# A state-space stage run as one stream of groups instead of two groups side by side

**Profile.** How to read it: one execution, slowest core, us unless ns; L and a number is a source line. 1 busy time by engine, 2 the same in 40 slices (tenths; PEclk the granted TensorE clock), 3 DMA queues, 4 the chain that set the end, 5 groups by cost and what they waited for, 6 DMA issues and landing times.

```text
span 2713.7 us, 49578 instructions
## 1 busy us (share of the span) xinstructions
PE 2251.3 (83%) x15964; PEld 1721.3 (63%) x15988; DVE 1529.7 (56%) x6018; ACT 1207.6 (45%) x3308; POOL 861.6 (32%) x1068
## 2 busy tenths in 40 slices
PE   4877677776999899999999898999968888499990
PEld 3666565665677576777777675556745656388880
DVE  4755655555899733333344374444736665466665
ACT  3733333333899711111111184455837776234330
POOL 1122222221111023332333420001114767566661
PEclk9978878888999988888888899999979998699995
DMA  6290000001000000000000100000000000122216
GB/s 185 102 412 2 0 0 0 0 0 39 17 15 15 9 0 1 0 0 0 0 0 0 65 0 1 0 0 1 0 1 18 28 30 32 48 71 71 71 51 186
DMA packets 57570, 99.74 MB, mean 37 GB/s; under 512 B 6462, under 2 KB 41284, under 8 KB 57088
## 3 DMA queue, kind: packets, MB, share of 16 engines
q1 hardware_dynamic: 45056, 70.62, 7.5%
q0 software_dynamic: 12416, 27.89, 3.4%
HBM read 42.36 MB, written 58.20 MB: 37 GB/s over the span
## 4 chain that ended last, share of the span: by engine, by line
PE 65%; DVE 11%; issue 9%; ACT 6%; POOL 5%; DMA 3%; DVEq 0%; ACTq 0%; SPq 0%; POOLq 0%
PE ps L1137 14%; PE ps L2031 6%; PE ps L2040 4%; PE ps L1110 3%; PE ps L1103 2%; DVE A L630 2%; PE ps L464 2%; ACT A L901 2%; PE ps L365 2%; PE ps L382 2%; DMA x<-x_dram 2%; DVE xn L291 1%; PE ps L367 1%; PE ps L358 1%; PE ps L502 1%
## 5 line engine op out<-in xcount | busy, mean ns | idle before, releaser
L1215 POOL TENSOR_TENSOR B<-B 128x512 f32<-128x512 f32 (+2 forms) x192 | 158.4, 825 | 314.8 <-DVE B L1169 303.5
L276 POOL TENSOR_TENSOR vare<-moments,small 128x4 f32<-128x4 f32 x112 | 22.6, 201 | 714.9 <-DVE moments L271 714.7
L1137 PE MATMUL ps<-big_rounded,A_rounded 128*128 128x512 f32 x512 | 206.6, 403 | 0.0
L2107 POOL DMA_INDIRECT y<-late x160 | 158.4, 990 | 99.1 <-ACT late L2068 60.0
L1169 DVE TENSOR_TENSOR B<-ps,gsm 128x512 f32<-128x512 f32 x128 | 81.6, 684 | 177.8 <-PE ps L1137 177.8
L330 ACT ACTIVATE xnt<-ps 128x512 f32<-128x512 f32 x32 | 19.1, 597 | 359.6 <-PE ps L321 359.6
L901 ACT ACTIVATE A<-A,row 128x128 f32<-128x128 f32 x512 | 161.0, 393 | 15.0 <-DVE row L959 13.6
L1137 PE MATMUL ps<-big_rounded,odd_and_o_rounded 128*128 128x512 f32 x512 | 163.2, 400 | 0.0
L2031 PE MATMUL ps<-B_rounded 128*114 128x512 f32 (+1 forms) x480 | 158.2, 411 | 3.2 <-DVE B_rounded L2180 1.6
L2198 DVE TENSOR_TENSOR A<-ps,C 114x512 f32<-114x512 f32 (+1 forms) x120 | 82.5, 688 | 103.8 <-ACT C L2062 103.8
L305 ACT ACTIVATE xn<-x,shift,rstd 128x128 f32 (+1 forms) x256 | 104.8, 483 | 63.8 <-DVE shift L297 63.8
(11 more groups left out here) (409 smaller groups left out, 6135.6 us busy)
## 6 DMA issues: line engine op xcount, KB each, us to landing
rows<-late SPq DMA_DIRECT2D x1, 34056.0 KB, 87.7
A<-y SPq DMA_DIRECT2D x16, 512.0 KB, 6.2
big<-big_dram SPq DMA_DIRECT2D x1, 4264.0 KB, 13.0
C<-adj_dram SPq DMA_DIRECT2D x16, 256.0 KB, 2.8
out_dram<-x SPq DMA_DIRECT2D x8, 512.0 KB, 3.7
small<-small_dram SPq DMA_DIRECT2D x1, 4017.5 KB, 12.0
y<-late POOLq DMA_INDIRECT x160
big<-down_dram SPq DMA_DIRECT2D x1, 2048.0 KB, 7.8
```

What stands on the lines that cost most here:

```text
L1137: ins = pe_.matmul(PS[g][(2, 0)[e % 2] + b][:, :], h, w[:, j * 2 * W + b * W:j * 2 * W + (b + 1) * W], start=j == 0 and n == 0, stop=j == ...
L1215: pool_.tensor_tensor(t[:, 0:half], t[:, 0:half], t[:, half:2 * half], ALU.add)\
L2107: pool.indirect_dma_start(y_dram, bass.IndirectOffsetOnAxis(ap=where, axis=0), y_out[b % 4][:, q * C:(q + 1) * C], None, bounds_check=2 * ...
```

**Starting point.**

- time, median of 3 runs (lowest to highest): 2714.36 us (2709.65 to 2714.47)
- the profiled execution: own time, span: 2715.45 us, 2713.7 us
- granted TensorE clock, mean over the span: 0.906
- busy: TensorE, its weight loads, VectorE, ScalarE, GpSimd: 2251.3, 1721.3, 1529.7, 1207.6, 861.6 us
- chain of waits, share of the span by engine: PE 65%, DVE 11%, issue 9%, ACT 6%, POOL 5%, DMA 3%

**Computes.**

```python
zxbcdt = x @ W_in
z, xBC, dt = split(zxbcdt, [256, 256 + 384])
conv = conv_b + sum(xp[:, k:k + L, :] * conv_w[:, k] for k in range(4))
xBC = silu(conv)
xh, Bmat, Cmat = split(xBC, [256, 256 + 64])
dt = softplus(dt + dt_bias)
Lmat = exp(segsum(dt * -exp(A_log)))                # 4 heads, 128 x 128, lower triangle
Y_diag = einsum('bcln,bcsn,bhcls,bcshp->bclhp', Cc, Bc, Lmat, xdt)
Y = (Y_diag + xh * D) * silu(z)
Y = Y * rsqrt(mean(Y * Y) + EPS) * norm_w
return (Y @ W_out) @ W_lin + b_lin
```

**Change tried.** The stage becomes a planned one. The eight PSUM banks are given out by purpose and shared by both groups: one for the transposed input and dt, one for z and the transposed x, one for C times B, one for the decay matrices, two for the convolution, two for y and what follows. Each step has a semaphore that counts it over all groups, each step waits for the last reader of its bank and of its tiles, and steps on several banks are split in halves or in single graphs. The multiply of the layer norm goes from VectorE (`ln_apply`) to ScalarE (`ln_scale`). The arithmetic stays. The core of the diff, in which a step that is only shown in part has its old body:

```diff
-PLANNED = (0, 4, 5, 6, 7)
-SHIFTED = (0, 4, 5, 6)
+PLANNED = (0, 1, 4, 5, 6, 7)
+SHIFTED = (0, 1, 4, 5, 6)
...
+        SSM_IN, SSM_MID, SSM_CB, SSM_SEG = PS[0][2], PS[0][3], PS[1][0], PS[1][1]
+        SSM_CONV, SSM_LATE = PS[0][0:2], PS[1][2:4]
...
+            def xnT(pe, i, g):
...
+                if g or not first(i):
+                    pe.wait_ge(sem["ssm_dtx"], nth_group(i, g, 2, -1))
...
+            def conv1(pe, i, g):
+                pe.wait_ge(sem["xnt_ready"], upto(PH_SSM, i, g))
+                if g or not first(i):
+                    pe.wait_ge(sem["ssm_sh2"], nth_group(i, g, 3, 0))
+                pe_.matmul(SSM_CONV[1 - g][:, :], slot(s("in_xbc"), 1), xnt[g][:, :], start=True, stop=True).then_inc(sem["ssm_conv"], 1)
+
+            def conv2(pe, i, g):
+                pe.wait_ge(sem["ssm_sh0"], nth_group(i, g, 3, 3))
+                pe_.matmul(SSM_CONV[g][:, :], slot(s("in_xbc"), 2), xnt[g][:, :], start=True, stop=True).then_inc(sem["ssm_conv"], 1)
...
+            def z0(pe, i, g):
+                pe.wait_ge(sem["xnt_ready"], upto(PH_SSM, i, g))
+                if g or not first(i):
+                    pe.wait_ge(sem["ssm_xd"], nth_group(i, g, 2, 0))
+                for e in (0, 1):
...
+            def xt0(pe, i, g):
+                pe.wait_ge(sem["ssm_silux"], nth_group(i, g, 1, 1))
+                pe.wait_ge(sem["ssm_gz"], nth_group(i, g, 2, 2))
...
+            def z1(pe, i, g):
+                pe.wait_ge(sem["ssm_gz"], nth_group(i, g, 2, 1))
...
+            def seg1(pe, i, g):
+                pe.wait_ge(sem["ssm_tri"], nth_group(i, g, 4, 2))
+                pe.wait_ge(sem["ssm_dec"], nth_group(i, g, 4, 1))
...
+            def y0(pe, i, g):
+                pe.wait_ge(sem["ssm_m"], nth_group(i, g, 4, 2))
+                pe.wait_ge(sem["ssm_xd"], nth_group(i, g, 2, 1))
+                if g or not first(i):
+                    pe.wait_ge(sem["ssm_ytc"], nth_group(i, g, 2, 0))
+                for e in (0, 1):
...
+            def y1(pe, i, g):
+                pe.wait_ge(sem["ssm_m"], nth_group(i, g, 4, 4))
+                pe.wait_ge(sem["ssm_xd"], nth_group(i, g, 2, 2))
+                if g or not first(i):
+                    pe.wait_ge(sem["x_new"], x_before(PH_SSM, i, g) + 1)
+                for e in (2, 3):
...
+            def yt0(pe, i, g):
+                pe.wait_ge(sem["ssm_yg"], nth_group(i, g, 2, 2))
...
+            def o(pe, i, g):
+                pe.wait_ge(sem["ssm_ytc"], nth_group(i, g, 2, 2))
...
+                    "sq": sq, "ytc0": ytc0, "ytc1": ytc1, "apply": lambda a, i, g: ln_scale(a, PH_SSM, i, g)}
...
-        SSM_WAY = ("D1.0 D.3 P.5 D.6 P0 T.5 A.7 T1.5 A1.5 D0 D0 A.2 A.2 D1.0 D.1 D.1 D1.0 P1.0 D1.0 A1.2 D1.2 T.9 A1.2 D1.2 T1.4 D1.2 "
-                   "T.6 T.6 A.6 A.6 T.6 D.5 A.6 D.5 T.6 D.5 A.6 D.5 T3.0 D1.2 A.5 T1.0 P.5 A1.2 T1.0 D.8")
+        SSM_PLAN = ("rstd:0.00 stats:5.46 mom:8.55 shift:9.40 xb:15.79 apply:18.23 xnT:19.82 xcp:24.09 dt:27.56 "
+                    "dtx:27.80 z0:28.10 dta:29.22 tz0:30.21 conv0:30.62 gz0:30.95 dte:31.19 sh01:32.83 z1:33.17 "
+                    "tap0:33.57 tz1:34.45 dtl:34.60 tri0:34.78 sh02:36.66 sh03:37.36 dts:37.84 gz1:38.48 conv1:38.56 "
+                    "conv2:39.42 da:39.96 tap1:40.17 sh11:40.70 tri1:40.74 sh12:41.16 tap2:41.34 sh13:41.59 "
+                    "tri2:42.84 sh21:43.08 seg0:43.35 sh22:43.48 tanhx:43.73 tri3:43.91 silux:44.02 xt0:44.68 "
+                    "dec0:45.88 tanhb:45.91 seg1:46.72 sh23:46.78 xt1:47.64 xd0:48.39 silub:48.68 xd1:49.26 cb:50.00 "
+                    "dec1:51.25 seg2:51.31 m0:51.89 seg3:52.40 dec2:52.51 m1:53.81 m2:54.25 m3:54.34 dec3:55.43 "
+                    "y0:58.04 yg0:59.86 y1:63.56 sq:68.86 yt0:70.06 yg1:70.70 ytc0:73.69 yt1:74.14 rms:75.57 "
+                    "ytc1:76.13 o:80.38 upd:84.53 ")
+        SSM_EVERY = 22.27
```

More of the change, by code:

```diff
@@ L310, in xn_transpose @@
             before = g + 1 - NG
-            if k in (1, 3) and first(i):
+            if k == 3 and first(i):
                 pe.wait_ge(sem["x_new"], x_phase_done(k))
-            elif k == 1 or first(i):
+            elif first(i):
                 pe.wait_ge(sem["x_new"], x_before(k, i, g))
@@ L470, in z_in @@
-            def z_in(pe, i, g):
-                pe.wait_ge(turn("ssm_taps", g), step_at(i, 3, 2))
-                for e in range(GRAPHS):
[L473 to L479, removed]
+            def xnT(pe, i, g):
+                if first(i) and g == 0:
+                    pe.wait_ge(sem["x_new"], x_phase_done(PH_SSM))
+                pe.wait_ge(sem["xn_ready"], upto(PH_SSM, i, g))
+                if g or not first(i):
+                    pe.wait_ge(sem["ssm_dtx"], nth_group(i, g, 2, -1))
+                for e in range(GRAPHS):
+                    ins = pe_.transpose(slot(SSM_IN, e), xn[g][:, e, :], s("ident"))
+                ins.then_inc(sem["xnt_psum"], 1)
@@ new lines, in z1, with xt1 @@
+            def z1(pe, i, g):
+                pe.wait_ge(sem["ssm_gz"], nth_group(i, g, 2, 1))
+                for e in (2, 3):
+                    ins = pe_.matmul(SSM_MID[:, e % 2 * 256:e % 2 * 256 + 256], slot(xnt[g], e), s("in_z"), start=True, stop=True)
+                ins.then_inc(sem["ssm_z"], 1)
+            def xt1(pe, i, g):
+                pe.wait_ge(sem["ssm_xd"], nth_group(i, g, 2, 1))
+                for e in (2, 3):
+                    for j in range(2):
+                        ins = pe_.transpose(slot(SSM_MID, e % 2 * 2 + j), A[g][:, j * W + e * N:j * W + (e + 1) * N], s("ident"))
+                ins.then_inc(sem["ssm_xt"], 1)
@@ new lines, in cb, with seg0 @@
+            def cb(pe, i, g):
+                pe.wait_ge(sem["ssm_silub"], nth_group(i, g, 1, 1))
+                if g or not first(i):
+                    pe.wait_ge(sem["ssm_m"], nth_group(i, g, 4, 0))
+                for e in range(GRAPHS):
+                    ins = pe_.matmul(slot(SSM_CB, e), Cc[g][0:S0, e * N:(e + 1) * N], Cc[g][0:S0, W + e * N:W + (e + 1) * N],
+                                     start=True, stop=True)
+                ins.then_inc(sem["ssm_cb"], 1)
+            def seg0(pe, i, g):
+                pe.wait_ge(sem["ssm_tri"], nth_group(i, g, 4, 1))
+                if g or not first(i):
+                    pe.wait_ge(sem["ssm_dec"], nth_group(i, g, 4, 0))
+                for h in range(H0):
+                    pe_.matmul(slot(SSM_SEG, h), tri_d[g][:, (0 * H0 + h) * N:(0 * H0 + h + 1) * N], s("upto"), start=h == 0, stop=False)
+                pe_.matmul(SSM_SEG[:, :].rearrange("p (h n) -> p h n", h=H0), ident_bf[:, :],
+                           past_bf[:, :].unsqueeze(1).to_broadcast([128, H0, N]), start=False, stop=True).then_inc(sem["ssm_seg"], 1)
@@ new lines, in seg1 @@
+            def seg1(pe, i, g):
+                pe.wait_ge(sem["ssm_tri"], nth_group(i, g, 4, 2))
+                pe.wait_ge(sem["ssm_dec"], nth_group(i, g, 4, 1))
+                for h in range(H0):
+                    pe_.matmul(slot(SSM_SEG, h), tri_d[g][:, (1 * H0 + h) * N:(1 * H0 + h + 1) * N], s("upto"), start=h == 0, stop=False)
+                pe_.matmul(SSM_SEG[:, :].rearrange("p (h n) -> p h n", h=H0), ident_bf[:, :],
+                           past_bf[:, :].unsqueeze(1).to_broadcast([128, H0, N]), start=False, stop=True).then_inc(sem["ssm_seg"], 1)
@@ new lines, in seg2 @@
+            def seg2(pe, i, g):
+                pe.wait_ge(sem["ssm_tri"], nth_group(i, g, 4, 3))
+                pe.wait_ge(sem["ssm_dec"], nth_group(i, g, 4, 2))
+                for h in range(H0):
+                    pe_.matmul(slot(SSM_SEG, h), tri_d[g][:, (2 * H0 + h) * N:(2 * H0 + h + 1) * N], s("upto"), start=h == 0, stop=False)
+                pe_.matmul(SSM_SEG[:, :].rearrange("p (h n) -> p h n", h=H0), ident_bf[:, :],
+                           past_bf[:, :].unsqueeze(1).to_broadcast([128, H0, N]), start=False, stop=True).then_inc(sem["ssm_seg"], 1)
@@ new lines, in seg3 @@
+            def seg3(pe, i, g):
+                pe.wait_ge(sem["ssm_tri"], nth_group(i, g, 4, 4))
+                pe.wait_ge(sem["ssm_dec"], nth_group(i, g, 4, 3))
+                for h in range(H0):
+                    pe_.matmul(slot(SSM_SEG, h), tri_d[g][:, (3 * H0 + h) * N:(3 * H0 + h + 1) * N], s("upto"), start=h == 0, stop=False)
+                pe_.matmul(SSM_SEG[:, :].rearrange("p (h n) -> p h n", h=H0), ident_bf[:, :],
+                           past_bf[:, :].unsqueeze(1).to_broadcast([128, H0, N]), start=False, stop=True).then_inc(sem["ssm_seg"], 1)
@@ new lines, in y0 @@
+            def y0(pe, i, g):
+                pe.wait_ge(sem["ssm_m"], nth_group(i, g, 4, 2))
+                pe.wait_ge(sem["ssm_xd"], nth_group(i, g, 2, 1))
+                if g or not first(i):
+                    pe.wait_ge(sem["ssm_ytc"], nth_group(i, g, 2, 0))
+                for e in (0, 1):
+                    o = e % 2 * 256
+                    for j in range(2):
```

(171 more changed lines are left out.)

263 lines of the change are left out of this document (145 added, 118 removed).

**Predicted.** TensorE was taken to become the limit: 15 intervals of 23.5 us plus about 60 us for the last group make a 412 us stage against 534, 122 us less, so 2592 us, between 2555 and 2650.

**Effect.** Faster: a run takes 4.5% less time than it did.

| | before | after |
|---|---|---|
| time, median (lowest to highest, runs) | 2712.01 us (2704.31 to 2714.47, 4) | 2589.24 us (2584.53 to 2590.63, 4) |
| ratio, with its 95% interval | | 0.9549 (0.9525 to 0.9573) |
| profiled execution: span, granted clock | 2713.7 us, 0.906 | 2586.0 us, 0.922 |
| state-space stage: first convolution product to the attention's first | 138.8 to 673.1 us | 137.9 to 543.0 us |
| between groups in the stage | 33.2 us (half of 66.5) | 23.83 us |

The stage became 129.2 us shorter (534.3 to 405.1) and the span 127.7 us, so nothing but the stage has to be explained. The medians lie 122.8 us apart, as the profiled execution of before, 2715.45 us, was 3.4 us above its median. An iteration of before took 66.5 us: the copy of the first group's transposed input (L330) starts at 137.02 us in the first iteration and at 602.39 us in the eighth.

What follows compares the result with a forecast made beforehand.

Steps and rivals of the forecast that it cites:

- The main cause: State-space stage: groups as one stream, half an iteration apart, so one group's VectorE taps run under another's matmuls; 122 us less.
- The distance between groups: State-space stage: 23.5 us between groups against 33.5 before, from TensorE's work of about 23 plus half a microsecond of waits.
- TensorE's own time: State-space stage: 20.3 us of TensorE work for a group at full clock, about 23 at a clock near 0.88.
- half a microsecond for that and other waits: State-space stage: half a microsecond a group for y's second half waiting on the previous group's update, and for other waits.
- The loop named as the remaining limit: State-space stage: second half of y waits for the previous group's update, which waits for its own transposes, copies and product.
- the added table loads: State-space stage, ScalarE: one more pair of table loads for two groups, within a rise to about 15 us a group.
- The end of the stage: State-space stage's end: one whole group of about 60 us that nothing hides, estimated from the 67 us a pair took.
- The norm on ScalarE: State-space stage: the normalisation's multiply moves to ScalarE; VectorE falls to some 17.6 us a group, ScalarE rises to about 15.
- an order that interlocks at 1.57 times its plan's distance: State-space stage: fixed orders interlock, 35 us a group, stage 585, kernel about 2765 us; chance of slower 0.04.
- The ratios of two other planned stages: Other streamed stages ran at 16.0 and 18.9 us between groups against planned 17.41 and 21.98, so the plan's 22.27 fits.

**Why the forecast time was met, and which of its steps were off.**

**The main cause.** The forecast said that running the groups as one stream makes the waiting on VectorE disappear under other groups' matmuls. That is shown. In the kernel before TensorE was idle 9.2 us and busy 23.5 us for a group, after the change 2.4 and 21.6 us. With banks, counts, split steps and the norm on ScalarE all as in the change, but an order that mixes the steps of two groups instead of four, the kernel took 2694.23 us; with four, 2589.24. So 105 of the 123 us come from the depth of the mixture: for each group TensorE was idle 6.6 us with two groups mixed and 2.4 us with four, and the same matmuls took 24.7 and 21.6 us, at a granted clock of 0.86 and 0.96. The other 18 us are what all the rest brings at the depth of before. Moving the norm's multiply alone in the old kernel brought 17 us, but in another order, so what the banks by purpose, the counts and the split steps bring by themselves was not measured. They are what lets four groups stand in the order at all, since with four banks to a group the eight banks hold only two groups. Staggering the two groups of the old kernel without them made it 90 us slower, 2800.31 us: TensorE's idle time stayed (110.7 and 112.2 us in six iterations), but the same matmuls took 339.0 instead of 282.4 us, at a clock of 0.75 instead of 0.85.

**The distance between groups: 23.5 us forecast, 23.83 measured, from two terms that were both off and cancelled, by luck.** The first was TensorE's own time: 20.3 us of work at full clock, "at a clock near 0.88 about 23". The work was about right, 20.6 us, but the clock rose to 0.96 and the work took 21.44 us, 1.6 less than forecast. The forecast kept the clock near the 0.80 and 0.87 of the stage before, and did not count on the clock that came with the filled gaps. The second was "half a microsecond for that and other waits". The waits were 23.85 - 21.44 = 2.4 us, five times that.

**The loop named as the remaining limit was the wrong one.** The forecast named the second half of y, waiting for the previous group's update. TensorE shows no wait there. It waits 2.0 us in every group before it transposes x, for a chain over three engines: second convolution product, tap on ScalarE, three taps on VectorE, tanh, silu. Inside that chain stood a load of ScalarE's function table, 1.283 us. The forecast had counted the added table loads as ScalarE's busy time (15 us a group forecast, 15.0 measured) and had not asked where in the order they fall. With the load moved behind the logarithm, where ScalarE idles, the kernel took 2559.09 us, 30 us less.

**The end of the stage: about 60 us forecast for the one group that nothing hides, 47.7 measured** (the stage's 405.1 us less 15 distances of 23.83). The estimate came from the 67 us of a pair side by side. A single group has less to wait for: with the order of one group at a time the distance is 44.4 us. Together, 5 us too little for the distances and 12 us too much for the end made the stage 7 us shorter than the 412 forecast. That the kernel's time was met to 3 us, 2589.24 against 2592, is luck again: the medians lie 122.8 us apart, while the profiled executions, in which the stage was measured, lie 127.2 us apart.

**The norm on ScalarE.** The forecast moved it from one busy time to the other and gave it no share of its own, and in the changed kernel it has none that can be seen: with the multiply back on VectorE it took 2590.43 us. There TensorE's wait in a group was 0.4 us longer and its busy time 0.4 us shorter, at a clock of 0.98 instead of 0.96, which nothing in the forecast covers. In the old kernel the same move was worth 17 us, since the multiply stood in VectorE's order ahead of the update that TensorE waited for.

**The rival, an order that interlocks at 1.57 times its plan's distance,** did not come about here: the measured distance is 1.07 times the plan's 22.27. The ratios of two other planned stages, 0.92 and 0.86, which the forecast took for a sign that 22.27 fits, were no better a guide.

**What to carry to other kernels.**

When a stage waits in fixed rounds, ask how many independent groups the order of each engine mixes before tuning any step: here one, two and four gave 44.4, 31.4 and 23.83 us a group with the same instructions. Banks given out by purpose let more groups in; what they pay without that was not measured here. Once the engine that limits is 90% busy, look for the one wait left in each round and read it back step by step over the engines; a table load in it is moved by one tiny activation placed where its engine idles. And read the clock beside the waits: here an order with the same idle time lost 90 us, nearly all of it by its lower clock.

**What the runs showed of the hardware.**

The granted clock of TensorE changed the price of a wait. With the table load moved out of the chain 1.0 us less of waiting in a group was 1.78 us less in all, with the clock going from 0.96 to 1.00. That was not expected; 15 to 20 us were forecast for the run and 30 measured.

The amount of waiting does not tell the clock. Six iterations of the old kernel had 110.7 us of idle TensorE and a clock of 0.85; with its two groups staggered they had 112.2 us and 0.75. And with the norm's multiply back on VectorE the changed kernel waited 0.4 us longer in a group and had 0.98 instead of 0.96. What in these orders sets the clock was not tried.

In these traces a table load on ScalarE waits for what the activation behind it waits for. With the norm's multiply back on VectorE ScalarE was idle for 2.05 us, and the load began only when the last of the taps of x (L751, 312.31 + 0.74 us) had ended:

```profile
312.31 0.74 DVE L751 SCALAR_TENSOR_TENSOR A<-ps,small,A 128x500 f32<-128x500 f32 x1
...
313.11 1.28 ACT L662 ACT_TABLE_LOAD   x1 [2.05 <-DVE A L751]
314.41 1.06 ACT L662 ACTIVATE B<-A 128x1024 f32<-128x1024 f32 x1
```

The Trainium skill, "ScalarE: Activation LUTs", section "What ACT_TABLE_LOAD costs", gives 1283 ns for the load, which the trace shows too, and about 1380 ns more for a drain, which it does not show: in the changed kernel the load starts 0.20 us after the activation ahead of it has ended, and tanh follows 0.02 us behind the load. So the 1.28 us measured are what a switch is counted at here.

One of the four products that GpSimd makes for the decay took about 2.0 us as a rule where its fellows took 1.04, with the same shape, and it was the one that lay beside VectorE's silu of x. In the changed kernel that is the fourth (L917, beside L804 from 319.00 us), a median of 2.03 us. With the norm's multiply back on VectorE the fourth ended before silu began, and all 16 of them took 1.04 to 1.05 us:

```profile
319.19 2.02 POOL L917 TENSOR_TENSOR big<-small,gsm 128x512 f32<-128x512 f32 x1
```

```profile
314.27 1.04 POOL L917 TENSOR_TENSOR big<-small,gsm 128x512 f32<-128x512 f32 x1
...
315.50 1.23 DVE L804 SCALAR_TENSOR_TENSOR A<-B,A 128x1024 f32<-128x1024 f32 x1 [1.02 <-ACT B L662]
```

With the table load moved the third product lay beside silu, and it was the third that took 2.02 us. VectorE's taps beside such a product did not slow it (L901 of the changed kernel, from 317.19 us, beside the tap L763, took 1.04 us). Nothing waited for the slow one.
